# An audio tower in float32: the norms' variance chain, the first layer's statistics and the order of VectorE's low parts are placed anew inside a round

**Profiler page.** One profiled execution on the slowest core, in us unless ns is written; L12 is line 12 of the kernel. 1 busy time (PEld: TensorE's weight loads), 2 busy tenths in 40 slices (PEclk: granted clock), 3 DMA queues, 4 the chain that ended last, 5 costly groups with the idle time before them and its releaser, 6 DMA issues.

```text
span 1134.9 us, 16264 instructions
## 1 busy us (share of the span) xinstructions
PE 1053.2 (93%) x5178; PEld 790.2 (70%) x5178; DVE 772.3 (68%) x1724; ACT 621.4 (55%) x1163; POOL 306.5 (27%) x764
## 2 busy tenths in 40 slices
PE   4298899999999999989999998999999999889998
PEld 3176666777766777767777775657777777678886
DVE  5756686686886687777668668764533647499983
ACT  2235555665665565675566566555344434467665
POOL 1511223121233211323222111000400503177841
PEclk9599999999999999999999999999999999999998
DMA  2511123101113101114111100002000000123222
GB/s 65 154 29 29 29 75 103 25 20 39 39 57 108 29 21 29 48 51 128 30 29 29 30 20 1 1 1 99 1 1 1 1 1 2 29 63 81 77 73 60
DMA packets 46787, 48.44 MB, mean 43 GB/s; under 512 B 14859, under 2 KB 43566, under 8 KB 44206
## 3 DMA queue, kind: packets, MB, share of 16 engines
q1 hardware_dynamic: 41058, 29.97, 8.8%
q0 software_dynamic: 5120, 17.31, 6.1%
q10 hardware_dynamic: 524, 0.12, 0.1%
HBM read 25.15 MB, written 13.63 MB: 34 GB/s over the span
## 4 chain that ended last, share of the span: by engine, by line
PE 74%; DVE 11%; ACT 6%; issue 4%; POOL 3%; DMA 1%; SPq 1%; ACTq 0%; DVEq 0%; POOLq 0%
PE bank L995 26%; PE bank L1420 18%; PE bank L1020 11%; PE bank L977 5%; PE bank L1045 3%; DVE A L799 2%; PE bank L1056 2%; PE bank L1872 2%; PE bank L962 2%; ACT A L595 1%; PE bank L1433 1%; DVE st L1656 1%; ACT sq L608 1%; POOL S L496 1%; DVE rr L881 1%
## 5 line engine op out<-in xcount | busy, mean ns | idle before, releaser
L995 PE MATMUL bank<-A,wc 128*128 128x512 f32 x1536 | 429.2, 411 | 0.0
L995 PEld LDWEIGHTS bank<-A,wc 128*128 128x128 f32 x1536 | 291.0, 191 | 70.4 <-ACT sq L608 6.7
L799 DVE SCALAR_TENSOR_TENSOR A<-bank,A 128x512 fp32r<-128x512 f32 x256 | 171.2, 682 | 128.9 <-ACT A L595 128.3
L595 ACT ACTIVATE A<-bank 128x512 fp32r<-128x512 f32 x256 | 149.0, 599 | 120.0 <-PE bank L977 116.1
L1420 PE MATMUL bank<-A,R 128*128 128x512 f32 x768 | 185.8, 395 | 3.1 <-ACT Y L1334 2.6
L1420 PEld LDWEIGHTS bank<-A,R 128*128 128x128 f32 x768 | 143.7, 188 | 40.3 <-ACT Y L1334 4.7
L1020 PE MATMUL bank<-A,wc 128*128 128x512 f32 x576 | 154.3, 407 | 3.6 <-DVE A L830 2.5
L977 PE MATMUL bank<-R,W 128*128 128x512 f32 x256 | 108.0, 425 | 42.4 <-DMA R<-scratch 24.2
L606 ACT ACTIVATE Y<-bank,bc 128x512 f32<-128x512 f32 x112 | 76.7, 685 | 118.6 <-PE bank L995 85.1
L1020 PEld LDWEIGHTS bank<-A,wc 128*128 128x128 f32 x576 | 108.6, 189 | 28.6 <-DVE A L830 3.4
L508 POOL DMA_DIRECT2D R<-scratch x64 | 34.2, 534 | 282.4 <-PE bank L977 278.0
(11 more groups left out here) (160 smaller groups left out, 1381.1 us busy)
## 6 DMA issues: line engine op xcount, KB each, us to landing
scratch<-S SPq DMA_DIRECT2D x44, 256.0 KB, 2.2
R<-scratch POOLq DMA_DIRECT2D x64, 176.0 KB, 3.3
GW<-wx SPq DMA_DIRECT2D x64, 129.0 KB, 2.2
R<-scratch POOLq DMA_DIRECT2D x64, 88.0 KB, 3.7
xs<-in_xpad SPq DMA_DIRECT2D x4, 642.5 KB, 5.7
wx<-in_wr SPq DMA_DIRECT2D x1, 2064.0 KB
out<-O SPq DMA_DIRECT2D x16, 128.0 KB, 2.0
wraw<-in_wconv SPq DMA_DIRECT2D x1, 1024.0 KB, 5.0
```

The lines of the kernel that those rows point to most:

```text
L595: nc.scalar.activation(A0[:, slot, 0, r, 1:T1 + 1], P0[r % 2][:, :], ACT.Relu).then_inc(h0_high, 1)
L799: nc.vector.scalar_tensor_tensor(A0[:, slot, 1, r, 1:T1 + 1], P0[r % 2][:, :], 0.0, A0[:, slot, 0, r, 1:T1 + 1].bitcast(F32), ALU.max, ALU ...
L995: mm = nc.tensor.matmul(conv_bank(g, s)[:, :], wc1[:, w, tap, :], A0[:, s % 2, x, r, o:o + T1], start=(n == 0), stop=(n == 23))
```

**Old kernel.**

- median of 3 runs: 1140.04 us (1136.68 to 1142.19)
- the profiled execution's own time: 1136.72 us
- its span in the profile: 1134.9 us
- TensorE matmul busy: 1053.2 us, 93%
- VectorE busy: 772.3 us, 68%
- ScalarE busy: 621.4 us, 55%
- GpSimd busy: 306.5 us, 27%
- mean granted TensorE clock: 0.976 of full speed

**Computes.**

```python
def _cnorm(x, g, b):                       # over the 128 channels of each time step
    m = jnp.mean(x, axis=1, keepdims=True)
    v = jnp.var(x, axis=1, keepdims=True, ddof=1)
    return (x - m) * jax.lax.rsqrt(v + EPS) * g[None, :, None] + b[None, :, None]

# x: (64 clips, 1, 10240)                  # 128 channels from conv0 on
h = jax.nn.relu(_cnorm(_conv(x, conv0_w, conv0_b, 5, 3), n0_w, n0_b))   # 2048 steps
h = jax.nn.relu(_cnorm(_conv(h, conv1_w, conv1_b, 4, 2), n1_w, n1_b))   # 512
h = jax.nn.relu(_cnorm(_conv(h, conv2_w, conv2_b, 2, 1), n2_w, n2_b))   # 256
h = jax.nn.relu(_cnorm(_conv(h, conv3_w, conv3_b, 2, 1), n3_w, n3_b))   # 128
...
return h + attention(layernorm(h)) + experts(layernorm(h))
```

**Modification.** On TensorE `variances` leaves its place between conv1's first and second clip and becomes a filler of the first, behind its eighth matmul; a step's `turn` stands behind the 14th matmul and its `quad` behind the fourth of the next clip. On VectorE `vs` and the four reciprocals stand between the low parts of clip 1 instead of clip 2, the set's `inverse` is cut in two halves between the low parts of clip 2, `quadratic` and `scale` move, and in the second part of the round `NORM_ORDER` and `SPLIT_ORDER` set the sequence. On ScalarE the norms' root stands among the relus of clip 2 and the set's root behind clip 2's. The rows of a set are made in other places.

```diff
@@ -636,6 +636,11 @@
         def gelu_ahead():
             pull(ahead_steps, 1)
+        def batch_roots(g):
+            act.wait_ge(iv_done, g * 4)
+            until(act, parts_done, g * 4 - 6)
+            nc.scalar.activation(rs[:, :], iv[:, :], ACT.Sqrt).then_inc(rs_done, 1)
+
         act.wait_ge(psetup, 1)
         for r in range(4):
             relu0(0, 0, r)
@@ -644,33 +649,28 @@
             tiles = tiles_of(g, conv_tiles, FULL)
             norms = tiles_of(g, norm_tiles, FULLN)
             conv1 = has(g, "conv1")
-            if root_at(g):
-                roots(root_at(g))
             for m in rows_at(g, 0):
                 high(m)
             if conv1:
-                for t in range(2):
+                for t in range(3):
                     for r in range(4):
                         relu0(g * 4 + (t + 1), (t + 1) % 2, r)
-                        if r == 1 and step_at(g, t):
+                        if r == 1 and t == 1 and has(g, "batch"):
+                            batch_roots(g)
+                        if (t, r) in ((1, 0), (2, 1)):
+                            for m in rows_at(g, t):
+                                high(m)
+                        if r == 2 and step_at(g, t):
                             turned_out(step_at(g, t))
-                    for m in rows_at(g, t + 1):
-                        high(m)
+                    if t == 1 and root_at(g):
+                        roots(root_at(g))
+                    if t == 2:
+                        for m in rows_at(g, 3):
+                            high(m)
                     centre(g, par, t, tiles[t])
-            if g >= NG:
+            else:
                 pull(ahead_steps, 3)
-            if has(g, "batch"):
-                act.wait_ge(iv_done, g * 4)
-                until(act, parts_done, g * 4 - 6)
-                nc.scalar.activation(rs[:, :], iv[:, :], ACT.Sqrt).then_inc(rs_done, 1)
-            if conv1:
-                for r in range(4):
-                    relu0(g * 4 + 3, 1, r)
-                    if r == 1 and step_at(g, 2):
-                        turned_out(step_at(g, 2))
-                for m in rows_at(g, 3):
-                    high(m)
-                centre(g, par, 2, tiles[2])
+                batch_roots(g)
             relus = [lambda n=n: relu(g, par, n, norms[n]) for n in range(len(norms))]
             centres = [lambda n=n: centre(g, par, n, tiles[n]) for n in range(3 if conv1 else 0, len(tiles))]
             ahead = []
@@ -754,14 +754,18 @@
             else:
                 nc.vector.tensor_copy(o, rq).then_inc(scaled, 1)
-        def inverse(group):
+        def inverse(group, parts=(slice(0, CH),)):
             dve.wait_ge(var_ready, (group + 1) * NSTEP)
             chain(nc.vector.tensor_scalar(rstd0[:, :], var0[:, :], 1.0 / (P - 1), EPS, ALU.mult, ALU.add))
-            nc.vector.reciprocal(var0[:, :], rstd0[:, :]).then_inc(inv_ready, 1)
+            for part in parts:
+                ins = nc.vector.reciprocal(var0[:, part], rstd0[:, part])
+                if part == parts[-1]:
+                    ins.then_inc(inv_ready, 1)
+                yield
         for j in range(NSTEP):
             quadratic(j)
-        inverse(0)
+        pull(inverse(0), 2)
         for m in range(NTAP):
             scale(m)
@@ -787,12 +791,16 @@
...
             chain(nc.vector.tensor_scalar(wmean[:, first:first + 8], wmean[:, first:first + 8], 1.0 / P, None, ALU.mult))
+            yield
...
-        split_taps(wc1, 0)
+            yield
+
+        pull(split_taps(wc1, 0), 5)
...
@@ -836,8 +844,11 @@
             norms = tiles_of(g, norm_tiles, FULLN)
             conv1 = has(g, "conv1")
             batch = has(g, "batch")
-            if root_at(g):
-                inverse(root_at(g))
+            between = iter(())
+            if g == 0:
+                between = split_taps(wc23, 8)
+            elif batch:
+                between = inverse_variances(g)
             for m in rows_at(g, 0):
                 scale(m)
             if conv1:
@@ -848,71 +859,81 @@
                             w1_part(r)
                         else:
                             pull(ahead_steps, 1)
-            if g == 0:
-                split_taps(wc23, 8)
-            if step_at(g, 0):
-                quadratic(step_at(g, 0))
+                    if r >= 1:
+                        pull(between, 1)
+            pull(between, 5)
             for m in rows_at(g, 1):
                 scale(m)
-            if batch:
-                dve.wait_ge(var_done, g)
-                nc.vector.tensor_scalar(vs[:, :], V[:, :], 1.0 / (P - 1), EPS, ALU.mult, ALU.add)\
-                    .then_inc(vs_done, 1)
-            for part, r in ((0, 0), (1, 1), (None, 2), (2, 3), (3, None)):
-                if conv1 and r is not None:
+            inverses = inverse(root_at(g), (slice(0, CH // 2), slice(CH // 2, CH))) if root_at(g) else iter(())
+            if conv1:
+                for r in range(4):
                     low0(g * 4 + 2, 0, r)
-                if batch and part is not None:
-                    if part == 0:
-                        dve.wait_ge(vs_done, g)
-                    c = slice(part * P, (part + 1) * P)
-                    nc.vector.reciprocal(iv[:, c], vs[:, c]).then_inc(iv_done, 1)
-            if step_at(g, 1):
-                quadratic(step_at(g, 1))
-            for m in rows_at(g, 2):
-                scale(m)
+                    if r == 0 and step_at(g, 0):
+                        quadratic(step_at(g, 0))
+                    if r in (1, 2):
+                        pull(inverses, 1)
+            else:
+                pull(ahead_steps, 3)
             if conv1:
                 low0(g * 4 + 3, 1, 0)
-            if g >= NG:
-                pull(ahead_steps, 3)
+                if step_at(g, 1):
+                    quadratic(step_at(g, 1))
             if batch:
+                parts_of_root(g, 0)
+            if conv1:
+                low0(g * 4 + 3, 1, 1)
+                for m in rows_at(g, 2):
+                    scale(m)
+            if batch:
+                parts_of_root(g, 1)
+            if conv1:
+                low0(g * 4 + 3, 1, 2)
+                low0(g * 4 + 3, 1, 3)
+            for m in rows_at(g, 3):
+                scale(m)
+
+            for n in range(8):
+                for part in NORM_ORDER[n]:
+                    if part < len(norms):
+                        normalise(g, par, part, norms[part])
+                for part in SPLIT_ORDER[n]:
+                    if part < len(norms):
+                        split(g, par, part, norms[part])
+                if n in (1, 4) and step_at(g, 2 + n // 4):
+                    quadratic(step_at(g, 2 + n // 4))
+                if n >= 4 and conv1:
+                    if has(g, "next"):
+                        low0(g * 4 + 4, 0, n - 4)
+                    else:
+                        w2_low_part(n - 4)
+            for m in rows_at(g, 4):
+                scale(m)
+            if NG - 1 <= g < LAST:
+                pull(ahead_steps, 5)
+
+        def inverse_variances(g):
+            dve.wait_ge(var_done, g)
+            nc.vector.tensor_scalar(vs[:, :], V[:, :], 1.0 / (P - 1), EPS, ALU.mult, ALU.add).then_inc(vs_done, 1)
+            dve.wait_ge(vs_done, g)
+            for part in range(4):
+                c = slice(part * P, (part + 1) * P)
+                nc.vector.reciprocal(iv[:, c], vs[:, c]).then_inc(iv_done, 1)
+                yield
+
+        def parts_of_root(g, n):
+            if n == 0:
                 dve.wait_ge(rs_done, g)
                 nc.vector.tensor_copy(mt[:, :], rs[:, :]).then_inc(parts_done, 1)
                 dve.wait_ge(parts_done, g * 4 - 3)
                 nc.vector.scalar_tensor_tensor(rr[:, :], mt[:, :], minus[:, 0:1], rs[:, :], ALU.mult, ALU.add)\
                     .then_inc(parts_done, 1)
-            if conv1:
-                low0(g * 4 + 3, 1, 1)
-            if batch:
+            else:
                 dve.wait_ge(parts_done, g * 4 - 2)
                 nc.vector.tensor_copy(mt[:, :], rr[:, :]).then_inc(parts_done, 1)
                 dve.wait_ge(parts_done, g * 4 - 1)
                 until(dve, spread, norms_before(g))
                 nc.vector.scalar_tensor_tensor(RS[:, :], mt[:, :], minus[:, 1:2], rr[:, :], ALU.mult, ALU.add)\
                     .then_inc(parts_done, 1)
-            if conv1:
-                low0(g * 4 + 3, 1, 2)
-                low0(g * 4 + 3, 1, 3)
-            if step_at(g, 2):
-                quadratic(step_at(g, 2))
-            for m in rows_at(g, 3):
-                scale(m)
-
-            for n in range(9):
-                if n < len(norms):
-                    normalise(g, par, n, norms[n])
-                if 0 <= n - 2 < len(norms):
-                    split(g, par, n - 2, norms[n - 2])
-                if n >= 5 and conv1:
-                    if has(g, "next"):
-                        low0(g * 4 + 4, 0, n - 5)
```

(23 more changed lines are left out.)

**Forecast.** The prediction took TensorE, 93% busy, to bound the kernel. Its terms, -11 + 5 - 7 - 2 + 8 + 2, summed to -5 us, giving 1135 us, range 1119 to 1148.

**Effect.** Slower: a run takes 1.1% more time than it did.

The changed kernel is slower: 1152.15 us median (1151.60 to 1152.66) against 1139.94 us of the kernel before in the same comparison, a ratio of 1.0109 with a 95% interval of 1.0086 to 1.0133. The spans of the two profiled executions are 1150.8 and 1134.9 us, 15.9 us apart.

What follows compares the result with a forecast made beforehand.

Steps and rivals of the forecast that it cites:

- A conv0 matmul waiting for a low part: In the rounds, conv0 waits for VectorE's low part two quarters earlier: 32.3 us in 49 cases, 20 us estimated real stall.
- TensorE's wait of 2.61 us: Third round of each set, behind ScalarE's `scale` and root; moving these away saves some 11 us, perhaps two clock dips included.
- new waits: Around the later rows of a set; may take back 5 us of the 11 us gained.
- The earlier root and reciprocals: Clip 2 of ordinary rounds: about 0.5 us saved in each, 7 us in all.
- the first round's weight split: First round: the long weight split, spread between low parts, saves perhaps 2 us.
- The new norm order: One more split, 0.42 + 0.69 us, ahead of the next clip's first two low parts; 0.6 us in 14 rounds, 8 us.
- 2 us for `quadratic`: Where `quadratic` also stands ahead of the next clip's first two low parts: 1.1 us in a few rounds.
- The strongest way to the other side: Split and `quadratic` cost 1.1 us every round, third round's wait only moves: about 1149 us; slower by over 0.5% had 0.23.

Runs made afterwards that it cites:

- The chain alone: Kernel of before with variances inside clip 0, reciprocals between clip 1's low parts, norms' root among clip 2's relus, second weight split spread; 1132.80 us, 0.9952 of before.

**Why the prediction was wrong.**

The forecast was 1135 us, a small gain, and the kernel took 1152.15 us. **The main cause of the slowdown is the new sequence of `normalise`, `split` and the next clip's low parts on VectorE.** With the old sequence put back and everything else as changed, the kernel took 1133.12 us, 19 us less; with the new sequence alone in the kernel of before it took 1157.70 us, 1.0172 of before (1.0138 to 1.0205). What in it costs most is that the next clip's first two low parts come behind one split more: with the new norm order kept and only these low parts moved ahead of the norms and splits of their pass, the kernel took 1135.22 us.

The names below are stretches of a round on TensorE, in this order: clips 0 to 3 (conv1 of four clips), conv3, conv2. Conv0 is the first layer, one matmul for each quarter of a clip, placed among the others; it waits until VectorE has taken the low part of the quarter two before. A `split` is two VectorE operations behind a norm. Plain rounds are those without work for the first layer's statistics, whose steps are `turn` and `quad` on TensorE and `quadratic` on VectorE. Point by point:

- *A conv0 matmul waiting for a low part is what stretches the rounds.* Right as to what costs: this wait of TensorE's weight loads grew from 32.3 to 36.6 us, and the idle time of the matmul engine put down to it from 12.8 to 16.3 us, between 100 and 700 us, though the longest case had gone. Of the 32.3 us before, the prediction took 20 us for real stall; 12.8 us show as idle time of the matmul engine. The sum did not use that figure.
- *In the third round of each set of four, TensorE's wait of 2.61 us, with the slower clock behind it, is worth 11 us less 5 us of new waits.* The direction was right and the gain larger. Moving the set's roots, its `inverse` and its rows, in a kernel that already had the earlier chain, is worth 11.4 us (1132.80 to 1121.45 us, in one comparison), new waits included: 1.26 us for the root that is spread (`RS`) in the third round, and the fourth round's clip 1, which went from 6.37 to 7.78 us. The chain alone did not remove that wait: it stayed at 2.12 us.
- *The earlier root and reciprocals save 0.5 us in each ordinary round, 7 us, and the first round's weight split 2 us.* Right in the plain rounds: clip 2 went from 7.40 to 6.88 us, a plain round from 38.9 to 38.4 us with the chain alone. In all it was less: that kernel took 1132.80 us against 1137.91 us, 5.1 us and not 9, since the chain alone also made the fourth round of each set longer by 0.8 to 2.4 us. The first round got 1.2 us shorter with the split spread.
- *The new norm order costs 0.6 us in each of 14 rounds, 8 us, and 2 us for `quadratic` where it stands there too.* **This is the step that failed: the charge of 0.6 us a round.** The mechanism was the one that the runs show for conv2, but the term of 8 us measured 17.7 us alone and 19 us within the change; the 2 us for `quadratic` measured 2.3 us. The prediction set a marginal wait of 0.29 us beside one split of 0.42 + 0.69 us and charged half of the split without a row that showed slack for the other half. At the second of the two low parts there was none: before, it ended at 620.17 us and the conv0 matmul that it releases started at 620.23 us. The added 1.1 us came through whole, 0.30 us at the first and 0.84 us at the second of two conv0 matmuls (1.38 → 1.68 us and 1.42 → 2.26 us, each from the start of what precedes it). VectorE was not busy throughout: from the first `normalise` to the second low part it stood idle for 1.41 us before and 1.71 us after, so what made the low part late was its place in the queue.
- *Part of the same term was of another kind.* The order of the norms, apart from the low parts, costs 0.22 us in clip 3 of a plain round and 1.4 us in clip 3 of a third round (6.67 us with the old sequence, 8.06 us with the new), where the spreading of a norm waits 1.19 us for `normalise`. The prediction had nothing for this. So the 19 us are not 14 times one figure: going from the old sequence to the new, with everything else as changed, the six rounds with neither steps nor `inverse` grew by 1.4 us each, the three third rounds by 2.4 us and the four full rounds with steps by 0.9 us, and the second round of the kernel got 1.3 us shorter.
- *No charge for the statistics' steps spread over two clips.* This was missing from the sum. With the old sequence in place, taking all the steps back to one clip each brought 1130.82 down to 1121.45 us, 9.4 us by the times and 9.0 us by the ratios to before, as the two were measured in different comparisons: each of the four full rounds with steps went from 43.6 to 41.5 us, the second round of the kernel from 42.6 to 41.1 us. In the changed kernel part of the cost appears as a 1.1 us wait of `turn` for the last `quadratic`, in five cases: the two share a bank, and VectorE frees it only behind two splits.

```profile
417.48 0.42 PE L973 MATMUL bank<-ident,xs 128*85 128x128 f32 x2 [1.05 <-DVE var L741]
```

The sum thus had the gains about right (11.4 + 5.1 us measured, 11 - 5 + 7 + 2 forecast) and the losses at a third (10 us forecast, some 31 us measured: 19 us for the sequence, 9.4 us for the steps and 2.3 us for the places of `quadratic`). The strongest way to the other side, named in advance at about 1149 us, was that the split ahead of the low parts would cost its whole 1.1 us in every round while the third round's wait would only move. Its first half happened. Its second did not: that wait went and a shorter one came. That its 1149 us lies near the 1152.15 us measured is in part luck, since the gain of 11.4 us from the roots and rows, which it left out, and the steps' cost of 9.4 us, which it lacked, nearly cancel.

Not isolated: the cost of the later rows by itself, and where the remaining 1.26 us wait for `RS` would go if they stood elsewhere. The share of the norm order in the third rounds is read from the rounds' lengths in the traces; no kernel had the norm order of before with only the low parts moved behind one split more.

**What to carry to other kernels.**

When an operation that can wait is put ahead of one that releases the bottleneck's next instruction, look whether that instruction already starts right behind its releaser. If it does, as here at 0.06 us, charge the operation's full time in every repetition. Lengths of rounds and of their parts, from one fixed instruction to the next, show in one table which part of a mixed change pays and which costs, where TensorE's busy sum moves by 0.3%. Check each kind of round: here a product of the plain round's loss and the number of rounds gave the right total only because larger and smaller losses made up for each other. And a bundle of reorderings should be undone part by part: here the chain, the roots and the rows were worth some 16 us (0.9849 of before), and the other parts cost 31 us on top (1121.45 to 1152.15 us).

**What the runs showed of the hardware.**

Some waits of TensorE of about 2 to 2.6 us in the middle of dense work were followed by a stretch at the lower of its two clock levels, and others of the same length were not. In the kernel before, the wait of 2.61 us stands in each of the three third rounds. The granted clock fell to the lower level behind the ones that ended at 153.6 and 485.0 us (5 us stretches at a mean of 0.67 and 0.66), and not behind the one that ended at 319.8 us:

```profile
320.00:325.00 5.00, 4.94 (x21) 3.39 (x21) 4.93 (x10) 1.62 (x3) 2.13 (x5) 1.00 0.20 57
```

The columns are the stretch, its length, busy us and number of instructions of TensorE, its weight loads, VectorE, ScalarE and GpSimd, the granted clock, the DMA share and GB/s. With the earlier chain alone in the kernel of before, one wait of 2.12 us was followed by this:

```profile
475.00:480.00 5.00, 2.88 (x10) 2.05 (x9) 2.03 (x4) 3.67 (x7) 1.41 (x2) 0.86 0.31 105
480.00:485.00 5.00, 5.00 (x19) 3.97 (x19) 1.86 (x3) 2.69 (x6) 3.75 (x8) 0.80 0.21 54
```

and one of 2.13 us, ended at 312.4 us, by a clock of 1.00. In the changed kernel no wait of the third rounds (1.26 and 1.19 us) was followed by the lower level; the stretches around the one at 499.7 us:

```profile
495.00:500.00 5.00, 3.74 (x16) 2.60 (x16) 4.93 (x9) 2.03 (x5) 1.94 (x2) 1.00 0.01 3
500.00:505.00 5.00, 4.98 (x22) 3.39 (x22) 3.79 (x8) 3.41 (x6) 3.62 (x9) 1.00 0.75 234
```

Values such as 0.66 and 0.86 are means over a stretch: each of these profiles has the granted clock at full or at half speed (2.4 or 1.2 GHz) and at nothing between. The Trainium skill, page "TensorE: Matmul & The Clock Gate", Part 1, says the same, that in the three kernels measured for it the gate was only ever seen at these two settings; by that, the traces agree.

The place of the variances cost TensorE next to nothing: clip 0 with the variances behind it and clip 1 took 8.66 + 6.37 = 15.03 us in a plain round, and with the variances inside clip 0 8.55 + 6.52 = 15.07 us.
